# How much background work a scan step draws, and how much is done at the chunk seam: two counts changed in an eight-core hybrid layer

### What does this kernel compute?

```python
x = x + attn_a(layernorm(x))   # x_proj = x @ B_w.T; h = A*h + x_proj over L; y = h @ C_w.T + x*D
x = x + ffn(layernorm(x))      # x @ (ternary(weight) * scale).T
x = x + attn_b(layernorm(x))   # selective scan, below
x = x + ffn(layernorm(x))

def attn_b(x):                 # D_INNER 2048, D_STATE 16, causal depthwise convolution of 4 taps
    x_branch, z_branch = split(x @ W_in)
    x_conv = silu(conv(x_branch) + conv_b)
    dt_low, Bm, Cm = split(x_conv @ W_x)
    dt = max(sigmoid(dt_low @ W_dt + b_dt) * (DT_MAX - DT_MIN) + DT_MIN, 1e-4)
    h = exp(dt*A) * h + (dt * x_conv) * Bm       # one state of 16 per channel, over L
    y = sum(h * Cm, over the 16 states) + x_conv * D
    return (y * silu(z_branch)) @ W_out
```

### Which lines change?

In each step n the last draw takes up to 3 pieces instead of 2, of `bg` while that has any and of `heavy` afterwards (within the same limit per group). Behind a chunk's last output projections 9 pieces of the next `bg` are emitted instead of 12, besides the two drawn between those projections. These are pieces of `post`: 8 of the layernorm, then FFN steps of 8 matmuls each, so 3 FFN steps instead of 6 stand ahead of the next scan. What is computed stays the same.

```diff
--- before.py
+++ after.py
@@ -816,7 +816,7 @@
                 em_z(3); em_car(3); em_y(2); em_y(3)
                 if n + 1 < NST:
                     em_dA(0, n + 1); em_dA(1, n + 1)
-                pull_h(2, 2 * jb)
+                pull_h(3, 2 * jb)
                 if n == NST - 4:
                     zok[0] = jb >= 1 or bg_done[0]
                 if zok[0] and n >= NST - 4:
@@ -883,7 +883,7 @@
             fn()
             if i == 3 or i == 7:
                 bgn_pull(1)
-        bgn_pull(12)
+        bgn_pull(9)
 
     def post(c):
         q = c % 2
```

### Where does the old version spend its time?

One profiled execution on the slowest core, in us unless ns is written; L12 is line 12 of the kernel. 1 busy time (PEld: TensorE's weight loads), 2 busy tenths in 40 slices (PEclk: granted clock), 3 DMA queues, 4 the chain that ended last, 5 costly groups with the idle time before them and its releaser, 6 DMA issues.

```text
span 9310.3 us, 57529 instructions; the slowest of 8 cores (9283.2 to 9310.3 us)
## 1 busy us (share of the span) xinstructions
PE 3691.1 (40%) x6786; PEld 758.8 (8%) x6786; DVE 7390.6 (79%) x10298; ACT 2551.2 (27%) x5369; POOL 0.2 (0%) x4
## 2 busy tenths in 40 slices
PE   1564334533255333643335433454334533251114
PEld 0110000100011000100001000010000100010000
DVE  2438996699957999489994899758995699959996
ACT  0122332233322333223322233223332233322221
POOL 0000000000000000000000000000000000000000
PEclk9565555555555555655556555655555555555555
DMA  4212221122211222112211122112221122211111
GB/s 169 87 42 52 57 57 42 51 53 55 55 46 43 56 57 56 51 40 58 56 50 46 47 57 58 45 43 57 57 55 44 49 51 55 57 48 48 50 49 44
DMA packets 727972, 510.27 MB, mean 55 GB/s; under 512 B 558963, under 2 KB 578676, under 8 KB 725492
## 3 DMA queue, kind: packets, MB, share of 16 engines
q1 hardware_dynamic: 727604, 506.60, 20.2%
HBM read 472.39 MB, written 34.08 MB: 54 GB/s over the span
## 4 chain that ended last, share of the span: by engine, by line
DVE 46%; issue 26%; PE 17%; DMA 6%; ACT 4%; DVEq 1%; SPq 0%; ACTq 0%
DVE s_h L775 17%; DVE s_zt L787 9%; DVE s_y L795 6%; DVE s_u L762 4%; PE ps_rbc L490 3%; PE ps_xd L490 3%; PE ps_m L433 2%; DVE s_h L770 2%; PE ps_q L437 2%; DVE s_x L869 1%; PE ps_a L598 1%; DMA s_tst<-x 1%; PE ps_b L598 1%; ACT s_dt L726 1%; DMA s_xc<-Win 1%
## 5 line engine op out<-in xcount | busy, mean ns | idle before, releaser
L775 DVE TENSOR_TENSOR_SCAN s_h<-s_da,s_Hcar,s_u 128x512 f32<-128x512 f32 x1792 | 2290.5, 1278 | 81.7 <-ACT s_Hcar L802 76.3
L756 ACT ACTIVATE s_da<-s_dt,s_Aneg 128x512 f32<-128x512 f32 x2048 | 1417.6, 716 | 2030.1 <-DVE s_h L775 1725.9
L762 DVE TENSOR_TENSOR s_u<-s_v,s_Bbc 128x512 f32<-128x512 f32 x2048 | 1363.2, 686 | 288.3 <-DMA s_Bbc<-bcr 232.1
L787 DVE TENSOR_TENSOR s_zt<-s_h,s_Cbc 128x512 f32<-128x512 f32 x1920 | 1296.2, 675 | 46.1 <-DVE s_y L795 0.5
L795 DVE TENSOR_TENSOR s_y<-s_y,s_zt 128x512 f32<-128x512 f32 x1920 | 1274.0, 684 | 0.0
L802 ACT COPY s_Hcar<-s_h 128x1 f32<-128x1 f32 x2048 | 388.7, 190 | 2549.4 <-DVE s_h L775 2270.6
L707 PE MATMUL ps_m<-s_xln,s_win 128*128 128x512 bf16 x256 | 149.5, 584 | 1897.1 <-DMA s_win<-wint 1742.4
L864 PE MATMUL ps_a<-s_yg,s_wo 128*128 128x512 bf16 x512 | 278.0, 543 | 377.5 <-DMA s_wo<-woutt 271.2
L864 PE MATMUL ps_b<-s_yg,s_wo 128*128 128x512 bf16 x512 | 277.9, 543 | 358.1 <-DMA s_wo<-woutt 272.7
L490 PE MATMUL ps_xd<-s_xln,s_wfp 128*128 128x512 bf16 x512 | 300.7, 587 | 203.6 <-DVE s_xln L471 114.3
L598 PE MATMUL ps_b<-s_xln,s_wfp 128*128 128x512 bf16 x536 | 285.7, 533 | 182.4 <-DVE s_x L869 47.3
(11 more groups left out here) (128 smaller groups left out, 3800.9 us busy)
## 6 DMA issues: line engine op xcount, KB each, us to landing
s_Bbc<-bcr SPq DMA_DIRECT2D x512, 256.0 KB, 3.2
s_Cbc<-bcr SPq DMA_DIRECT2D x512, 256.0 KB, 3.4
s_wfp<-wft SPq DMA_DIRECT2D x128, 256.0 KB, 3.1
s_wfp<-wint SPq DMA_DIRECT2D x128, 256.0 KB, 3.8
s_win<-wint SPq DMA_DIRECT2D x128, 256.0 KB, 3.9
s_wo<-woutt SPq DMA_DIRECT2D x256, 128.0 KB, 3.2
s_xc<-Win SPq DMA_DIRECT2D x8, 2048.0 KB, 10.6
s_tst<-x SPq DMA_DIRECT2D x32, 512.0 KB, 3.5
```

The source lines that it names most:

```text
L756: p.add("scalar", (lambda jj=jj, idx=idx: (lambda e: e.activation(s_da[jj % 2][:, :], s_dt[jj][:, :], AF.Exp, scale=s_Aneg[:, idx:idx + 1] ...
L762: p.add("vector", (lambda jj=jj, np2=np2: (lambda e: e.tensor_mul(s_u[jj % 2][:, :], s_v[jj][:, :], s_Bbc[np2][:, :])))(), reads=[b_v[jj], ...
L775: p.add("vector", (lambda jj=jj, h2=h2, idx=idx: (lambda e: e.tensor_tensor_scan(s_h[h2][:, :], s_da[jj % 2][:, :], s_u[jj % 2][:, :], s_H ...
L787: p.add("vector", (lambda jj=jj, h2=h2, np2=np2: (lambda e: e.tensor_mul(s_zt[h2][:, :], s_h[h2][:, :], s_Cbc[np2][:, :])))(), reads=[b_h[ ...
```

### How fast was the old version?

| | |
|---|---|
| median of 3 runs | 9313.34 us |
| profiled execution, time | 9311.8 us |
| its span, slowest core | 9310.3 us (all cores 9283.2 to 9310.3 us) |
| busy: VectorE (DVE) | 7390.6 us, 79% |
| busy: TensorE (PE) | 3691.1 us, 40% |
| busy: ScalarE (ACT) | 2551.2 us, 27% |
| chain that ended last | DVE 46%, issue 26%, PE 17%, DMA 6%, ACT 4% |
| mean granted TensorE clock | 0.561 of full speed |

### What did the forecast say?

VectorE was taken to idle behind a serial string at seven seams and be nearly full in jb=1 to 3. 35 us for seven scans plus 20 us for 21 groups made 9313 + 55 = 9368; predicted 9365 us, range 9265 to 9430.

### What happened to the run time?

Slower: a run takes 2.4% more time than it did.

The change makes the kernel slower: 9543.94 us against 9320.49 us (medians of 8 runs each), ratio 1.0244, 95% interval 1.0233 to 1.0256, so 223 us more. The prediction was 9365 us, range 9265 to 9430.

The account below looks back on a forecast made before the run.

Parts of the forecast that it names:

- the background: In seven scans, six pieces per step leave fewer steps of n under the serial string: 5 us each, 35 us.
- the third heavy piece: In jb=1 to 3, three heavy pieces hold about one step's TensorE time: 1 us waiting in 21 groups, 20 us.
- The seam: At each of seven seams between chunks, three FFN steps of 5.56 us leave: 16.7 us less.
- That nearly all of it would return: Inside the next scan, from n=0, the moved FFN steps delay the transposes, giving back nearly all of 16.7 us per seam.
- the strongest way to the other side: n=0 and n=1 hide the three FFN steps: 117 us less, half given back, about 9255 us; chance of faster 0.26.
- The count that both kernels stand at the first layernorm after n=2: By pieces, both versions reach the first layernorm at the end of n=2, so the waits only shift; 32 pieces remain.

### Why the direction was right and the size was not

The change was predicted to cost 55 us (35 for the background, 20 for the heavy stage) and cost 223. The main cause is the third heavy piece, that is, the third piece of the heavy stage that each step now draws: with it alone the kernel took 129 us more. The change without it, six background pieces per step and nine at the seam, took 105 us more.

- **The third heavy piece was priced at 1 us in each of 21 groups, and that term failed most.** The reason given was that two projections and a convolution are about one step's worth of TensorE time. It cost 6.2 us in each by itself (129 us), and in the change the groups jb=1 to 3 are 134 us longer by the mean of the eight cores. On the average of four steps the estimate of TensorE's work was near: its matmuls take 49.9 us, counted from start to start, and four steps are 49.3 us of VectorE work. What it left out is that TensorE cannot work through: the work is a string (projection, cast, convolution, activations, product, then the next pair's weights, which are loaded only after the convolutions have let go of their buffers), and TensorE waits 9.0 us per group in it, mostly for an accumulator bank that VectorE has to empty (5.2) and for those weights (2.3). At two pieces per step the same ten pieces have five steps, 69.5 us, and these waits find room; at three they have four, the string takes some 63 us (62.7 to 64.1 in the four kernels measured), and VectorE is idle for about 10 of them. The chain that ended last shows it: in the stretch from a group's start to the last product of its second pair, TensorE has 7% of the chain before and 33 to 40% in the four kernels with three pieces. Its busy time, 40.7 of 63.5 us in one such stretch, hides it, because matmuls that count 0.58 us start 0.73 us apart.
- **Where VectorE waits is a matter of order only.** Emitting the convolution's activations later took 63 us from the waits for ScalarE's copies and put 71 on those for the load of B, at no gain; loading B and C earlier as well brought the kernel to 214.5 us above before, and moved the rest again. Neither shortens TensorE's two waits (7.4 us per group in the change, 8.0 and 7.3 in these). Whether a third accumulator bank in rotation or second buffers for the convolution weights would shorten the string was not tried, nor was moving the product `s_xc` out of the batch that draws its convolution (some 60 us of the waits), so which link sets its length stays open.
- **The mechanism of those waits** was not foreseen, though the order of emission was known. The Trainium skill, "PSUM — Partial Sum Buffer", section "Engine vs sequencer instructions", says that ScalarE's and VectorE's queues are strictly first in, first out. The trace agrees: the scan stood 4.09 us for a 0.18 us copy that was queued behind a convolution's activations.
- **The seam** was to lose 16.7 us seven times, three FFN steps of 5.56 us: right, 128 us in all, 18.3 each.
- **That nearly all of it would return** inside the next scan held for the pair of edits and not as a rule. With both, the wait for B stayed (231 us, 232 before) and the moved FFN results were waited for 14 us per scan (0.4 before). With nine pieces at the seam alone the kernel took 84 us less: the stores and loads of x moved against the steps, and the wait for B fell from 232 to 94 us. This is the mechanism that the prediction named as the strongest way to the other side.
- **The background was to cost 5 us per scan, 35 in all, because at six pieces per step fewer steps lie under its string; this step failed too.** Six background pieces alone cost 21 us, 3 per scan, since the string shortens with the steps in it (250.0 us with 7.5 steps done against 269.5 with 9.0). Together with nine at the seam the cost is 105 us. Against before, most of this is longer waiting for the layernorm's sums, 249.7 us instead of 161.4. The count that both kernels stand at the first layernorm after n=2 was right (steps done: 3.0 in both), but it says nothing of the places on which pieces fall. A step has three places for one piece between scan work and a last place for three at once. With six and nine, three of the four pieces of the middle layernorm's sums, the row operations among them, fall into one such batch: VectorE meets the row operations with nothing between, and waits 12.0 us per scan against 3.9 before (means of the six middle scans); for the first layernorm 7.7 against 4.1.
- **The two edits were added as independent terms, and they are not.** Alone they make +21 and -84 us, together +105, which is 168 us more than their sum. The layernorm's sums do not account for this: they grow by 34 and 45 us with the two edits alone and by 88 with both. The wait for B does, for the greater part: -20 and -138 us alone, -1 with both. With six per step and nine at the seam the first store of output and the first three loads of x fall into the batches at the end of n=0 and n=1, directly ahead of the loads of B for n=1 and n=2, and VectorE waits for both again, 10.3 and 23.8 us in one scan. With six per step and six at the seam, one whole step further than twelve, the kernel took 92 us less than before. Only part of that is the places: against six and nine the waits for the sums fall by 48 us (the first two layernorms wait 3.9 and 2.4 us, the third 9.0 instead of 4.1), but 80 us come from products at the start of a scan that no longer stand behind the seam's FFN.
- **A difference that is none:** the seams of the changed kernel and of the kernel with only the heavy draw put back are 868.8 and 886.7 us long on the slowest cores, though emitted alike. Over the eight cores they are 869 to 882 and 867 to 887 us, with means of 875.4 and 872.5, so this is scatter between cores. By such means seams and jb=0 together cost 89 us in the one and 91 in the other.

### What carries over to other kernels?

Background work that is drawn a fixed number of pieces per step is limited by the string of its own dependent pieces, and a busy share does not show that limit: measure how long one unit of it takes from first load to last result, with the waits of the engine that carries it, and draw it no faster. Two knobs that shift the same sequence of pieces against the steps need not add: which pieces fall together into a batch decides which waits grow, for a producer and its consumer, and for a transfer that stands ahead of the main loop's own loads. So count positions modulo the pieces per step before adding terms. When a wait goes away and the time stays, look for the next link of the same string before blaming the queue that was just put right.
